# Convolutions in run order with scans, node rows of two levels as one chain, source rows made per edge in the first attention layer

**Profiler page.** One profiled execution on the slowest core, in us unless ns is written; L12 is line 12 of the kernel. 1 busy time (PEld: TensorE's weight loads), 2 busy tenths in 40 slices (PEclk: granted clock), 3 DMA queues, 4 the chain that ended last, 5 costly groups with the idle time before them and its releaser, 6 DMA issues. The chain is left out here.

```text
span 5047.0 us, 57326 instructions
## 1 busy us (share of the span) xinstructions
PE 2328.9 (46%) x13807; PEld 2143.3 (42%) x13807; DVE 3382.1 (67%) x11258; ACT 2283.5 (45%) x5624; POOL 3076.5 (61%) x2488
## 2 busy tenths in 40 slices
PE   3775666678878864432433000275664000004453
PEld 3664665678767863331322000275654000004453
DVE  6886556557778766765665788555553777766775
ACT  3664222222268864442443222365553344446675
POOL 3555777756455504873863776388886777535766
PEclk9999777779978876555555555577777555556676
DMA  5986777678778843444986576344543455534332
GB/s 181 308 302 226 235 226 227 201 246 294 261 217 248 240 138 104 135 146 103 202 201 198 107 170 149 116 101 90 102 90 52 159 177 183 173 138 114 99 99 58
DMA packets 556169, 860.17 MB, mean 170 GB/s; under 512 B 321902, under 2 KB 332733, under 8 KB 555836
## 3 DMA queue, kind: packets, MB, share of 16 engines
q1 hardware_dynamic: 324364, 534.49, 32.7%
q0 software_dynamic: 110224, 165.34, 17.6%
q10 hardware_dynamic: 121248, 156.68, 8.6%
HBM read 483.02 MB, written 375.89 MB: 170 GB/s over the span
## 5 line engine op out<-in xcount | busy, mean ns | idle before, releaser
L1326 POOL DMA_INDIRECT gat_G<-gt,IDR x588 | 780.1, 1327 | 440.1 <-POOLq L75 196.0
L1016 POOL DMA_INDIRECT a_gcn_G<-h,IDX x392 | 406.5, 1037 | 354.6 <-PE ps L1086 196.3
L1069 ACT ACTIVATE a_gcn_DG<-ident,META 128x128 f32<-128x128 f32 x588 | 180.9, 388 | 647.5 <-DVE a_gcn_S L1047 647.1
L1084 PE MATMUL ps<-a_gcn_S,a_gcn_G 128*96 128x128 f32 x1176 | 281.6, 329 | 219.0 <-issue 102.9
L1824 POOL DMA_INDIRECT res<-att_O,IDR x196 | 322.0, 1643 | 97.3 <-issue 56.4
L526 POOL DMA_INDIRECT find_S<-search,find_kc x196 | 198.4, 1012 | 226.3 <-DVE find_kc L520 174.6
L2277 PE MATMUL ps<-ident,tl_SPR 128*96 128x128 f32 x196 | 48.7, 424 | 618.8 <-DVE tl_SPR L2268 585.3
L1403 PE MATMUL ps<-ident,gat_N 128*96 128x128 f32 x392 | 96.8, 425 | 479.3 <-DVE gat_N L1379 479.3
L2277 PEld LDWEIGHTS ps<-ident,tl_SPR 128*96 128x96 f32 x196 | 35.3, 195 | 631.9 <-DVE tl_SPR L2268 615.0
L826 PE MATMUL ps<-r_h_W,r_h_HT 97*128 97x96 f32 x1568 | 284.4, 354 | 41.2 <-ACT r_h_HT L775 28.2
L1084 PEld LDWEIGHTS ps<-a_gcn_S,a_gcn_G 128*96 128x96 f32 x1176 | 207.4, 209 | 223.3 <-issue 155.8
(11 more groups left out here) (484 smaller groups left out, 8941.9 us busy)
## 6 DMA issues: line engine op xcount, KB each, us to landing
hx<-r_h_XH ACTq DMA_DIRECT2D x56, 672.0 KB, 4.6
h<-r_h_O ACTq DMA_DIRECT2D x112, 336.0 KB, 4.3
a_gcn_DR<-in_dst_lin SPq DMA_DIRECT2D x84, 448.0 KB, 7.3
nr<-gat_N SPq DMA_DIRECT2D x84, 364.0 KB, 4.3
res<-zero_zero SPq DMA_DIRECT2D x85, 350.0 KB, 9.0
gt<-r_gt_O ACTq DMA_DIRECT2D x56, 364.0 KB
gt<-gat_O SPq DMA_DIRECT2D x56, 364.0 KB, 2.9
nd_R<-res SPq DMA_DIRECT2D x28, 700.0 KB, 6.8
```

Of the source, the lines that this page charges most:

```text
L1016: po.indirect_dma_start(out=G[:, k, c, :], out_offset=None, in_=table, in_offset=bass.IndirectOffsetOnAxis(ap=rows_of[:, n * C + c:n * C + ...
L1084: last = nc.tensor.matmul(z, rows_, S[:, k, c, :], start=True, stop=not gcn)
L1326: po.indirect_dma_start(out=G[:, b, c, :], out_offset=None, in_=table, in_offset=bass.IndirectOffsetOnAxis(ap=index[:, n * C + c:n * C + c ...
```

**Starting point.**

- time, median of 3 runs: 5049.77 us (5043.77 to 5058.07)
- profiled execution, its time: 5048.76 us
- its span: 5047.0 us
- PE busy: 2328.9 us (46%)
- DVE busy: 3382.1 us (67%)
- ACT busy: 2283.5 us (45%)
- POOL busy: 3076.5 us (61%)
- mean DMA rate: 170 GB/s

**Task.**

```python
h = jnp.maximum(_layernorm(x, axis=-1), 0.0)
# first block: three convolutions, relu after the first two
#   deg  = segment_sum(w_a, dst_a);  dis = rsqrt(deg);  norm = dis[src_a] * w_a * dis[dst_a]
#   (the edges, and a loop of weight 1 on every node)
#   conv(h) = segment_sum((h @ W)[src_a] * norm[:, None], dst_a) + b
x = x + _L0_gnn_ref(h, edge_index, edge_weight, L0_gnn_W1, L0_gnn_b1, L0_gnn_W2, L0_gnn_b2, L0_gnn_W3, L0_gnn_b3)
h = jnp.maximum(_layernorm(x, axis=-1), 0.0)
# second block: three attention layers of 4 heads over the same edges
#   h' = h @ W;  e = leaky_relu(alpha_s[src] + alpha_d[dst], 0.2);  softmax over the edges of a dst
#   out = segment_sum(h'[src] * alpha, dst) + bias
x = x + _L1_gnn_ref(h, edge_index, L1_gnn_W, L1_gnn_att_src, L1_gnn_att_dst, L1_gnn_bias)
```

**Change tried.** The convolutions hold edges in run order like the attention layers: messages are scaled gathered rows, a scan with reset flags sums the runs, and the transposing matmul adds the node's own row by a diagonal of its self weights. The first row of a run that crosses partitions is corrected after the last turn. The first convolution gathers rows of x and normalizes them per edge, with the node's own rows, which the search stage gathers into `x0d`; no normalized copy `hx` is stored. The node rows of levels one and two are made as one chain of 56 chunks beside the search, those of the third beside the first and second convolution, 28 chunks each. The third convolution also makes the destination scores of the first attention layer. That layer gathers rows of `x1` and makes normalization and product per edge; the tables `gt` and their two `rows` works are gone.

```diff
-        run(g, find_sources(g), rows(g, "h1"))
-        run(g, aggregate(g, "gcn1"), rows(g, "h2"), first_of_source(g))
-        run(g, aggregate(g, "gcn2"), rows(g, "x1"))
-        run(g, aggregate(g, "gcn3"), rows(g, "gt"))
-        run(g, rows(g, "gt_edges"))
+        run(g, find_sources(g), node_chain(g))
+        run(g, conv(g, 1), node_last(g, 0, NCH // 2))
+        run(g, conv(g, 2), node_last(g, NCH // 2, NCH // 2), first_of_source(g))
+        run(g, conv(g, 3))
         run(g, gat(g, 0), plain_y(g, 0, 9))
...
+    def fetch_own(po, n):
+        b4, i = n % 4, n // 4
+        po.wait_ge(so[b4], 16 * i)
+        for c_ in range(C):
+            po.indirect_dma_start(out=OWN[:, b4, c_, :], out_offset=None, in_=t["x"],
+                                  in_offset=bass.IndirectOffsetOnAxis(ap=IDR[:, R_DST, n * C + c_:n * C + c_ + 1], axis=0),
+                                  bounds_check=g["last_of"][NP], oob_is_err=False).then_inc(st[own[b4]], 16)
...
+    def store_own(sp, n):
+        b4, i = n % 4, n // 4
+        sp.wait_ge(st[own[b4]], base[own[b4]] + 16 * C * (i + 1))
+        sp.dma_start(run_rows(d["x0d"], n), OWN[:, b4]).then_inc(so[b4], 16)
...
+    w.on("sync", (store_own, 2), before=load, after=end_sp)
     w.on("vector", (coarse, 0), (fine, 1), before=begin, after=end)
-    w.on("gpsimd", (fetch, 0))
+    w.on("gpsimd", (fetch, 0), (fetch_own, 0))
     return w
...
+def node_chain(g):
...
     def apply(act, n):
+        k, b = n % 2, n % 4
+        act.wait_ge(st["nb"], n + 1)
+        act.wait_ge(st["tr1"], max(2 * n - 2, 0))
         for c in range(C):
+            last = act.activation(H[:, k, c, :], A[:, b, c, :], ACT.Relu, bias=small[:, b, 4, c:c + 1],
                                   scale=small[:, b, 2, c:c + 1])
         last.then_inc(st["h"], 1)
...
+    def keep1(act, n):
+        b = n % 3
+        act.wait_ge(sa[b], 16 * (n // 3))
+        act.wait_ge(st["tr2"], max(2 * n - 4, 0))
+        for q, tiles in enumerate(HALVES):
+            act.wait_ge(st["mm1"], 2 * n + q + 1)
+            z = ps[:, 1024 + 512 * q:1024 + 512 * q + len(tiles) * D].rearrange("p (c w) -> p c w", w=D)
+            act.activation(O1[:, b, tiles[0]:tiles[-1] + 1, :], z, ACT.Relu).then_inc(st["ev1"], 1)
...
+    def turn2(pe, n):
+        b = n % 3
+        for h, tiles in enumerate(HALVES):
+            pe.wait_ge(st["ev1"], 2 * n + h + 1)
+            pe.wait_ge(st["ht2"], max(2 * n + h - 1, 0))
+            for c in tiles:
+                last = nc.tensor.transpose(ps[0:D, 2048 + c * P:2048 + (c + 1) * P], O1[:, b, c, :], ident[:])
+            last.then_inc(st["tr2"], 1)
...
+    def keep2(act, n):
+        k = n % 2
+        act.wait_ge(sb_[k], 16 * (n // 2))
+        for q, tiles in enumerate(HALVES):
+            act.wait_ge(st["mm2"], 2 * n + q + 1)
+            z = ps[:, 3072 + 512 * q:3072 + 512 * q + len(tiles) * D].rearrange("p (c w) -> p c w", w=D)
+            act.activation(O2[:, k, tiles[0]:tiles[-1] + 1, :], z, ACT.Relu).then_inc(st["ev2"], 1)
...
+    w.on("sync", (load, 0), (store1, 4), (store2, 5), before=begin_sp, after=end_sp)
+    w.on("vector", (shift, 1), (stats, 0), before=begin_v)
+    w.on("scalar", (turned2, 4), (keep1, 3), (turned1, 2), (apply, 1), (keep2, 4), (root, 0))
+    w.on("tensor", (turn1, 2), (multiply2, 4), (turn2, 3), (multiply1, 2), before=begin_pe)
...
+def node_last(g, first, items):
...
+    def load(sp, n):
+        sp.wait_ge(st["tr"], max(2 * n - 4, 0))
+        sp.dma_start(A[:, n % 3], chunk_rows(d["h2"], first + n, EP)).then_inc(ld[n % 3], 16)
+        sp.wait_ge(st["ev"], max(2 * n - 4, 0))
+        sp.dma_start(X[:, n % 3], chunk_rows(t["x"], first + n)).then_inc(lx[n % 3], 16)
...
+    w.on("sync", (load, 0), (store, 4), before=begin_sp, after=end_sp)
+    w.on("vector", (turned, 2), (add_x, 3), before=begin_v)
+    w.on("tensor", (turn, 2), (multiply, 3), before=begin_pe)
...
+def conv(g, layer):
...
     def fetch(po, n):
+        b = n % 4
+        po.wait_ge(st["h" if lead else "ms"], max(n - 3, 0))
         for c in range(C):
+            po.indirect_dma_start(out=G[:, b, c, :], out_offset=None, in_=table,
+                                  in_offset=bass.IndirectOffsetOnAxis(ap=index[:, n * C + c:n * C + c + 1], axis=0),
+                                  bounds_check=g["last_of"][table.shape[0]], oob_is_err=False).then_inc(got[b], 16)
...
+    def stats(v, n):
+        k = n % 2
+        v.wait_ge(got[n % 4], base[f"g{n % 4}"] + 16 * C * (n // 4 + 1))
+        v.wait_ge(ld[n % 3], 16 * (n // 3 + 1))
+        v.wait_ge(st["h"], max(n - 1, 0))
+        norm_stats_of(v, st["var"], [G[:, n % 4], OWN[:, n % 3]], small[:, k], S6)
...
+    def apply(act, n):
+        k = n % 2
+        act.wait_ge(st["nb"], n + 1)
+        act.wait_ge(st["ms"], max(n - 1, 0))
+        act.wait_ge(st["tr"], max(2 * n - 2, 0))
+        for s, (H, X) in enumerate(((HS[:, k], G[:, n % 4]), (HO[:, k], OWN[:, n % 3]))):
+            for c in range(C):
+                last = act.activation(H[:, c, :], X[:, c, :], ACT.Relu, bias=small[:, k, 4, s * C + c:s * C + c + 1],
+                                      scale=small[:, k, 2, s * C + c:s * C + c + 1])
+        last.then_inc(st["h"], 1)
...
+    def messages(act, n):
+        k = n % 2
+        act.wait_ge(got[n % 4], base[f"g{n % 4}"] + 16 * C * (n // 4 + 1))
+        act.wait_ge(st["acc"], max(n - 1, 0))
+        for c in range(C):
+            last = act.activation(MSG[:, k, :, c], G[:, n % 4, c, :], ACT.Copy, scale=g["NORM"][:, n * C + c:n * C + c + 1])
+        last.then_inc(st["ms"], 1)
...
+    def messages_lead(v, n):
+        k = n % 2
+        v.wait_ge(st["h"], n + 1)
+        v.drain()
+        v.tensor_tensor(MSG[:, k].rearrange("p e c -> p c e"), HS[:, k],
+                        over(g["NORM"][:, n * C:(n + 1) * C].unsqueeze(2), [P, C, D]), ALU.mult).then_inc(st["ms"], 1)
...
+    def flags(act, n):
+        k = n % 2
+        act.wait_ge(st["acc"], max(n - 1, 0))
+        act.activation(FP[:, k, :, 1:C], over(F["same_prev"][:, n * C + 1:n * C + C].unsqueeze(1), [P, D, C - 1]), ACT.Copy)\
+            .then_inc(st["fp"], 1)
...
+    def sums(v, n):
+        k = n % 2
+        v.wait_ge(st["ms"], n + 1)
+        v.drain()
+        v.scalar_tensor_tensor(out=MSG[:, k, :, 0], in0=ACC[:, 1 - k, :, C - 1], scalar=F["same_prev"][:, n * C:n * C + 1],
+                               in1=MSG[:, k, :, 0], op0=ALU.mult, op1=ALU.add)
+        v.drain()
+        v.wait_ge(st["fp"], n + 1)
+        v.wait_ge(st["tr"], max(2 * n - 2, 0))
+        v.wait_ge(zs[k], 16 * (n // 2))
+        v.tensor_tensor_scan(ACC[:, k].rearrange("p e c -> p (e c)"), FP[:, k].rearrange("p e c -> p (e c)"),
+                             MSG[:, k].rearrange("p e c -> p (e c)"), 0.0, ALU.mult, ALU.add).then_inc(st["acc"], 1)
...
+    def diagonal(v, n):
+        k = n % 2
+        v.wait_ge(st["tr"], max(2 * n - 2, 0))
+        for c in range(C):
+            last = v.tensor_scalar(DG[:, k, c, :], ident[:], g["SELF"][:, n * C + c:n * C + c + 1], None, ALU.mult)
+        last.then_inc(st["dg"], 1)
...
+    def turn(pe, n):
+        k = n % 2
+        pe.wait_ge(st["acc"], n + 1)
+        pe.wait_ge(st["dg"], n + 1)
+        if lead:
+            pe.wait_ge(st["h"], n + 1)
         else:
+            pe.wait_ge(ld[n % 3], 16 * (n // 3 + 1))
+        own_ = HO[:, k] if lead else OWN[:, n % 3]
+        for h, tiles in enumerate(HALVES):
+            pe.wait_ge(st["zt"], max(2 * n + h - 1, 0))
+            for c in tiles:
+                z = ps[0:D, c * P:(c + 1) * P]
+                nc.tensor.matmul(z, ACC[:, k, :, c], ident[:], start=True, stop=False)
+                last = nc.tensor.matmul(z, own_[:, c, :], DG[:, k, c, :], start=False, stop=True)
+            last.then_inc(st["tr"], 1)
...
+    def store_z(sp, n):
+        k = n % 2
+        sp.wait_ge(st["acc"], n + 1)
+        sp.dma_start(d["zr"].rearrange("(p n) f -> p n f", n=ECH)[:, n, :], ACC[:, k].rearrange("p e c -> p (e c)"))\
+            .then_inc(zs[k], 16)
...
+    def end_po(po):
+        po.wait_ge(st["fs"], 1)
+        po.indirect_dma_start(out=BLK[:], out_offset=None, in_=d["zr"],
+                              in_offset=bass.IndirectOffsetOnAxis(ap=g["FIXB"][:], axis=0),
+                              bounds_check=g["last_of"][P * ECH], oob_is_err=False).then_inc(got[0], 16)
+        po.indirect_dma_start(out=FW[:], out_offset=None, in_=own,
+                              in_offset=bass.IndirectOffsetOnAxis(ap=g["FIX"][:], axis=0),
+                              bounds_check=g["last_of"][EP], oob_is_err=False).then_inc(got[0], 16)
+        if final:
+            po.indirect_dma_start(out=X0F[:], out_offset=None, in_=d["x0d"],
+                                  in_offset=bass.IndirectOffsetOnAxis(ap=g["FIX"][:], axis=0),
+                                  bounds_check=g["last_of"][EP], oob_is_err=False).then_inc(got[0], 16)
+        po.wait_ge(st["fo"], 1)
```

(150 more changed lines are left out.)

988 lines of the change are left out of this document (420 added, 568 removed), and 4 rows, old and new, of the table st.

**After the run.** Run time went up by 9.3%.

The changed kernel took 5518.45 us (median of 4 runs, 5510.79 to 5520.41), the kernel before 5046.77 us beside it: ratio 1.0934, 95% interval 1.0911 to 1.0956. It is slower by 9.3%; 4890 us had been forecast, 8 in 10 between 4790 and 5000.

The account below looks back on a forecast made before the run. The prediction bounded stages mostly by their fullest engine: GpSimd's gathers in the search, VectorE in the first convolution. Terms -153 + 130 + 0 - 70 - 139 + 75 = -157 us gave 4893; predicted 4890, 8 in 10 between 4790 and 5000.

Parts of the forecast that it names:

- VectorE then leads: First convolution: GpSimd's gathers halve to 7 per turn, VectorE sets 13 to 14 us; stage 563 to about 410, -153.
- Second convolution, forecast 370: Second convolution: loses half its node chunks but gets a tail, estimated 12.5 us per turn; stage 370 to 370.
- Third convolution, forecast 340: Third convolution: loses all its node chunks but gets a tail, estimated 11.5 us per turn; stage 410 to 340, -70.
- Search, forecast +130: Search: own-row gathers move in, 7 to 14 per turn at 1.39 us; 545 instead of 415 us, +130.
- the way to a slower kernel: Search, convolutions, attention: TensorE slow with twice the node work, chains of waits hold the rest; 5106 us, slower 0.09.
- Edge rows, forecast -139: Edge rows before the first attention layer: their own stage goes, -139 us.
- First attention layer, forecast +75: First attention layer: more ScalarE work, two table loads a turn, some idle time; turn 12 to 14.5 us, +75.
- the estimate of 13: First attention layer: ScalarE's work per turn goes from about 5 to an estimated 13 us.

**Why the prediction was wrong.**

**The main cause: order, not work.** The step that failed is the wait in the three convolutions. The forecast took each turn as the work of its fullest engine ("VectorE then leads", 13 to 14 us in the first, 12.5 and 11.5 in the others) and put waiting for other engines at nothing. The three stages make 583 us of the miss, of 628 in all (5518 against 4890). In the changed kernel no engine was full there: in the first convolution the fullest, VectorE, had 10.4 us of work in a turn of 20.5. The turn was a closed ring of waits over ScalarE, VectorE and TensorE, because one engine's list of steps put a step that waits for this turn's result ahead of a step whose input lay ready: on TensorE in the first convolution, on ScalarE in the third. Proof: with the same instructions and only three lists of steps reordered, the kernel went from 5518 to 5126 us; the first convolution from 617 to 413 us, the third from 601 to 417.

**Second convolution, forecast 370, measured 485.** Two rings. The longer ran through SyncE's queue: the load of the table of sources, 448 KB, for the count that runs beside this convolution stood behind a load that waits for VectorE's node sum of the same turn, and VectorE waited for it 158 us in 420. Reordering ScalarE's steps without touching the load gave nothing there (484). Issuing the load a turn earlier gave 371, and that with the steps reordered 321, which is 49 below the forecast. At 321 no ring is left: GpSimd makes its gathers without a wait, 9.6 us per turn. The forecast had not looked at what the work beside the convolution waits for; before the change that work stood beside the first convolution, where 14 gathers per turn set the pace. That they hid its load is not shown by a run.

**Third convolution, forecast 340, measured 601.** The same kind of ring, VectorE waiting 337 of 530 us for ScalarE's messages. With ScalarE making messages before it evicts: 417. With VectorE evicting and taking statistics before the scan as well: 342, the forecast within 2 us. But the forecast had no reason of this kind: TensorE is then the fullest engine, 267 of 300 us, and VectorE has 7 us of work per turn.

**Search, forecast +130, measured +130.** Right, and by its reason: 14 gathers per turn at 1.39 us. With the 196 own-row gathers back in the first convolution the search took 424 us, 121 less, at the same node work. So the doubled node work, feared as the way to a slower kernel, cost next to nothing: with it and without the added gathers the search stage is 9 us over the 415 us of before.

**Edge rows, forecast -139.** Right: the stage is gone.

**First attention layer, forecast +75, measured +127.** The mechanism was right and the size off. ScalarE's work went from 165/28 = 5.9 us per turn (the forecast read about 5) to 340/28 = 12.1, with 53 table loads of 1.28 us in it, close to the estimate of 13. The idle time was not a tenth of the turn, as assumed, but 138 us in 460: ScalarE waited for TensorE 124 us of them. Two changes of order, made together, gave 42 us back (540 to 498): TensorE turns the next source rows before it multiplies, and ScalarE evicts them while it does. What holds the 10 us over the forecast that are left was not tested.

**The sum, had the orders been right.** With the steps of all these stages reordered and the load a turn earlier the kernel takes 4859 us, 0.960 of before, and the forecast of 4890 is within 0.7% of that. Part of this is luck, as two errors cancelled. The forecast put VectorE's work in the first convolution at 13 to 14 us per turn, and it was 10.4; the stage met its 410 us (413) because waits still fill a turn of 13.1 us. In the second it put 12.5 us where no engine had more than 9.7. It did name the danger as the way to a slower kernel (the stages run on their chains of waits, not on busy time), at 5106 us; but it put the three convolutions together at 110 us less than before, where they took 360 us more, and it gave any slower result less than a tenth of the chances.

**What the reading of the profile missed.** The step lists in the diff give the rings without any run: an engine's list, the lag of each step, and each wait. In the third convolution ScalarE's list has `turned` (it evicts the sums that TensorE turned, two turns back) ahead of `messages` (one turn back). That means: messages of turn n wait for sums whose scan waited for messages of turn n-1. The Trainium skill, in Perfetto Trace Analysis, Identifying the Most-Contended Engine, says to work on the engine with the highest occupancy. This case's trace disagrees for the first convolution: the fullest engine, VectorE at 47%, kept its work (291 and 293 us) and the stage fell by 204 us. The same page's Optimization Strategy says to look on that engine for the gaps and for the semaphore that ends each, and with this the trace agrees: VectorE's gap of 7.5 us in one turn ended at ScalarE's normalization, and one step further back stood the 12.8 us that ScalarE idled before it evicted TensorE's product.

**What to carry to other kernels.**

When work is moved into a software pipeline of several engines, write down for each engine the order of its steps with their lags, and follow each wait once around: if the walk comes back one turn later, the sum of the steps on it is a floor for the turn, however idle the engines are. Within a turn put first the steps whose inputs are a turn old, and those that others wait for before those that only free a buffer; a load in a shared queue is issued a turn before it is needed, and not behind a wait for this turn's result. When a stage that one engine held (here GpSimd's gathers) is relieved, look for the chains that it hid.

**What the runs showed of the hardware.**

TensorE's clock was part of the rings' length. The turned sums of one tile, two pairs of matmuls, took 0.85 us where the granted clock was 0.50, which is 1.2 GHz (1392.7 to 1396.5 us in the second convolution of the kernel after), and 0.57 us where it was 1.00, 2.4 GHz (1399.4 to 1403.4 us with the early load alone). In that last kernel a turn with the sums mostly at 0.52 took 12.1 us, and the next, with the sums at 1.00, 11.0. What TensorE did before it had the low clock differed: in one turn of the first convolution it had been idle for 10.67 us, and the clock stayed at 0.50 through the next 5.2 us, all of them busy. In the turn of 12.1 us it had been idle for 1.7 us, started its sums at 0.98, and fell to 0.52 in the middle of them.

The mean granted clock does not follow a stage's idle time in a simple way. It rose as the first convolution's ring was shortened (0.66 to 0.75), and in the second convolution from 0.78 with both rings to 0.89 with neither, where PE's busy time for the same matmuls fell from 272 to 239 us. But with the steps reordered and the load still late it was 0.70, in a stage 15 us shorter, with 321 us of PE busy time. In the search it was 1.00 before and 0.75 after, though TensorE was busy for 67% and 70% of the stage. Why is open.

A load of 448 KB in the second convolution took 5.9 us to land in the median of the kernel after, but 7.9 us from issue to use (1207.15 to 1215.08) in one turn where five transfers of 336 KB had been issued in the 2.5 us before it.
